# Hybrid Mamba, feed-forward and attention layer: batch 1's z products, their silu and its first scanned state moved into batch 0's feed-forward block

## What was changed

The z products of chunks 2 and 3 leave the last states of batch 0 and come into the feed-forward block. ScalarE no longer copies them and takes one silu over all, but takes the silu of each from PSUM (`z_gate`). The decays of batch 1's first state are made beside batch 0's last states (`early_decays`), into the `du` columns of batch 0's first chunk. That state's drive comes ahead of the last scan of batch 0, its scan at unit 4 of the block, and the second state's drive where the first one's was. The last state of each batch has its whole drive on VectorE. GpSimd's delta*u for chunk 3 no longer waits until four units of the block are done.

```diff
--- before.py
+++ after.py
@@ -91,11 +91,11 @@
     [("dt", 3, 0)],
     [("softplus", 2)],
     [("b3_rest", 2), ("du", 2)],
-    [("b3_mid", 2), ("b3_sub", 2), ("z", 2, 0), ("z", 2, 1), ("b3_high", 3)],
-    [("b3_low", 2)] + outs("z", 2) + [("z", 3, 0)],
-    [("z", 3, 1), ("half_turn", 0)],
-    outs("z", 3) + [("half_turned", 0), ("b3_rest", 3)],
-    [],
+    [("b3_mid", 2), ("b3_sub", 2), ("b3_high", 3)],
+    [("b3_low", 2)],
+    [("half_turn", 0)],
+    [("half_turned", 0), ("b3_rest", 3)],
+    [("early_decays", 0)],
     [("b3_mid", 3)],
 ]
 
@@ -145,7 +145,7 @@
     sum((side_use(s) for s in TURN_FIRST + ALONE), [])
     + sum((side_use(s) for n in range(NST + 4) for s in MIDWAY.get(n, []) + BESIDE[n]), []) + [("out", 0, 1)]
     + sum((side_use(s) for n in range(NST + 4, 2 * NST) for s in MIDWAY.get(n, []) + BESIDE[n]), []) + [("out", 1, 1)]
-    + [("half", 1, 1), ("half", 2, 1), ("kv", (0, 0), 2), ("half", 3, 1), ("kv", (0, 1), 2), 
+    + [("z0", NCH, 1), ("z1", NCH, 1), ("z0", NCH + 1, 1), ("half", 1, 1), ("z1", NCH + 1, 1), ("half", 2, 1), ("kv", (0, 0), 2), ("half", 3, 1), ("kv", (0, 1), 2), 
        ("half", 4, 1), ("half", 5, 1), ("out", 3, 1), ("half", 6, 1), ("half", 7, 1),
        ("half", 8, 1), ("kv", (1, 0), 2), ("half", 9, 1), ("kv", (1, 1), 2), ("half", 10, 1), ("half", 11, 1)]
 )
@@ -158,7 +158,8 @@
 
 def pool_states(q):
 
-    return tuple(sorted(POOL_STATES + EXTRA_STATES)) if q >= NCH else POOL_STATES
+    states = sorted(POOL_STATES + EXTRA_STATES) if q >= NCH else POOL_STATES
+    return tuple(states[:-1] if q % NCH == NCH - 1 else states)
 
 
 def pool_made(q):
@@ -327,6 +328,7 @@
         c_stored = sem("c_stored")
         c_loaded = sem("c_loaded")
         dA_ready = sem("dA_ready")
+        early_decay = sem("early_decay")
         B_ready = sem("B_ready")
         dbu_ready = sem("dbu_ready")
         b_loaded = sem("b_loaded")
@@ -398,8 +400,14 @@
 
             return q * NST + i * NPT + r - 1 in VISITS
 
+        def is_early(q, i, r):
+
+            return (q, i, r) == (NCH, 0, 0)
+
         def decay_of(q, i, r, h):
 
+            if is_early(q, i, r):
+                return du[:, 0, h, 0:CH]
             return ahead[:, h, :] if behind_visit(q, i, r) else ps[:, DA + h, :]
 
         def row_of_b(state_n):
@@ -407,7 +415,7 @@
             if state_n in POOL_STATES:
                 return b_rows[:, POOL_STATES.index(state_n), :]
             e = EXTRA_STATES.index(state_n)
-            return zs[:, 0, 1, e * CH:(e + 1) * CH] if e < 2 else du[:, 0, 0, 0:CH]
+            return zs[:, 0, 1, e * CH:(e + 1) * CH] if e < 2 else du[:, 0, 0, CH:]
 
         def b3_full(k):
 
@@ -627,9 +635,8 @@
                 for n in range(NST):
                     products(q, n // NPT, n % NPT)
                     beside(NST * q + n)
+            delta_u(NCH + 1)
             root(ROOTS_FIRST + 1)
-            pool.wait_ge(act_ready, FC)
-            delta_u(NCH + 1)
             normalise(2)
             normalise(3)
             for m in range(2 * NST):
@@ -681,7 +688,7 @@
 
                 if i == 4:
                     act.wait_ge(scores_ready, TILES)
-                copy_out(("half", i), [xT_of(b)[:, cols(h)]], uses=2 if i in (1, 6) else 1)
+                copy_out(("half", i), [xT_of(b)[:, cols(h)]], uses=2 if i == 6 else 1)
 
             def step(name, k, *args):
 
@@ -698,6 +705,8 @@
                     copy_out(("turn", k), [xT_of(b)[:, cols(k)]])
                 elif name == "half_turned":
                     half_turned(k)
+                elif name == "early_decays":
+                    early_decays()
                 elif name in ("x_out", "z_out"):
 
                     h = args[0]
@@ -774,7 +783,8 @@
                     if not (q == 0 and is0(i) and r == 0):
                         act.wait_ge(h_ready, k + (h - 1))
                     s.activation(ps[:, DA + h, :], delta[:, b, h, c * CH:(c + 1) * CH], ACT.Exp,
-                                 scale=a_sb[:, h, bass.ds(i * NPT + r, 1)]).then_inc(dA_ready, 1)
+                                 scale=a_sb[:, h, bass.ds(i * NPT + r, 1)])\
+                        .then_inc(dA_ready, EH + 1 if (q, i, r, h) == (NCH, 0, 1, 0) else 1)
                     if c == 0 and not (is0(i) and r == 0):
 
                         sl = (2 * r + h - 2) % SLOTS
@@ -809,6 +819,14 @@
                     ins = s.activation(xn[:, t, :], x_of(b)[:, t, :], ACT.Identity, scale=rstd[:, t:t + 1], bias=shift[:, t:t + 1])
                 if p:
                     ins.then_inc(xn_ready, 1)
+
+            def early_decays():
+
+                act.wait_ge(side_copied, DONE["dt1", NCH])
+                act.wait_ge(dbu_ready, STEPS)
+                act.wait_ge(pool_dbu_ready, pool_made(1))
+                for h in range(EH):
+                    s.activation(decay_of(NCH, 0, 0, h), delta[:, 1, h, 0:CH], ACT.Exp, scale=a_sb[:, h, 0:1]).then_inc(early_decay, 1)
 
             def last_states(q):
                 for j in range(STEPS - 2, STEPS):
@@ -848,6 +866,14 @@
                         whole_turns(units[n])
                     if n == 0 and groups[0] < 6:
                         silu_sin_tables()
+
+            def z_gate(k, h):
+
+                w = FIRST[f"z{h}", k]
+                if (k, h) == (NCH, 0):
+                    act.wait_ge(mamba_added, NCH)
+                act.wait_ge(side_filled, w + 1)
+                s.activation(zs[:, 1, h, cols(k)], ps[:, BANK[w], :], ACT.Silu).then_inc(side_copied, 2 if (k, h) == (NCH, 0) else 1)
 
             def kv_copy(b, h, j):
                 dst = (kT(b)[:, cols(h)], flat(vt[:, h * HT:(h + 1) * HT, :]))[j]
@@ -906,12 +932,16 @@
                 if n == 1:
                     act.wait_ge(side_copied, DONE["z1", 1])
                     s.activation(zs[:, 0, :, cols(1)], zs[:, 0, :, cols(1)], ACT.Silu).then_inc(z_ready, 1)
-                elif n == 3:
-                    s.activation(zs[:, 1, :, :], zs[:, 1, :, :], ACT.Silu).then_inc(z_ready, 1)
                 elif n == 2:
                     step("b3_low", NCH + 1)
+                elif n == 3:
+                    z_gate(NCH, 0)
+                    z_gate(NCH, 1)
                 elif n == 4:
+                    z_gate(NCH + 1, 0)
                     half_turned(1)
+                elif n == 6:
+                    z_gate(NCH + 1, 1)
             ffn((0, 1), aside)
             exp_tables()
             act.wait_ge(q_ready, 2 * FC)
@@ -919,7 +949,8 @@
                 q, n = NCH + m // NST, m % NST
                 if n == 0:
                     act.wait_ge(du_ready, q + 1)
-                decays(q, n // NPT, n % NPT)
+                if m:
+                    decays(q, n // NPT, n % NPT)
                 if m == NST:
                     last_states(q - 1)
                 if m == 0:
@@ -1132,7 +1163,10 @@
                         dve.wait_ge(pool_dbu_ready, pool_made(q) + pool_states(q).index(i * NPT + r) + 1)
                     else:
                         dve.wait_ge(dbu_ready, k + (h + 1))
-                    dve.wait_ge(dA_ready, k + (h + 1))
+                    if is_early(q, i, r):
+                        dve.wait_ge(early_decay, h + 1)
+                    else:
+                        dve.wait_ge(dA_ready, k + (h + 1))
                     if not (q == 0 and is0(i) and r < 2):
                         dve.wait_ge(prod_ready, k + (h + 1 - SLOTS))
                     initial = 0.0 if c == 0 else state[:, bass.ds(i * (2 * NPT) + (2 * r + h), 1)]
@@ -1150,7 +1184,7 @@
                     scan(q, i, r)
                 if i * NPT + r < NST - 1:
                     drive(q, i + (r + 1) // NPT, (r + 1) % NPT)
-                elif q % NCH < NCH - 1:
+                elif q < 2 * NCH - 1:
                     first_drive(q + 1)
                 if q % NCH and i * NPT + r == 1:
                     gate(q - 1)
@@ -1161,7 +1195,10 @@
 
                 b, c = q // NCH, q % NCH
                 dve.wait_ge(y_added, STEPS * (q + 1))
-                dve.wait_ge(z_ready, min(q + 1, NCH + 1))
+                if b:
+                    dve.wait_ge(side_copied, DONE["z1", q])
+                else:
+                    dve.wait_ge(z_ready, q + 1)
                 for h in range(EH):
                     v_.tensor_tensor(y2[:, h, :], ps[:, YY + h, :], zs[:, b, h, c * CH:(c + 1) * CH], ALU.mult).then_inc(y2_ready, 1)
 
@@ -1347,14 +1384,17 @@
                     half_normalise(1)
                 elif (n, j) == (6, 0):
                     half_norm(2)
+                elif (n, j) == (4, 1):
+                    scan(NCH, 0, 0)
                 elif (n, j) == (9, 0):
-                    first_drive(NCH)
+                    drive(NCH, 0, 1)
             ffn((0, 1), aside)
             half_norm(3)
 
             for m in range(2 * NST):
                 q, n = NCH + m // NST, m % NST
-                scan_state(q, n // NPT, n % NPT)
+                if m:
+                    scan_state(q, n // NPT, n % NPT)
```

(15 more changed lines are left out.)

## What the kernel has to compute

```python
# x: (2, 1024, 128); D_MODEL 128, E_INNER 256, N_STATE 16, D_FF 512
def mamba(hidden, ...):
    x = rmsnorm(hidden, norm_w)
    x_in, z = split(x @ W_in)
    x_act = silu(causal_dwconv(x_in, conv_w))
    dt_lr, Bm, Cm = split(x_act @ W_x)
    delta = softplus(dt_lr @ W_dt + b_dt)
    # scan over the sequence, for 256 channels x 16 states
    h = exp(delta * A) * h + (delta * x_act) * Bm ;  y = sum_n h * Cm
    y = (y + x_act * D_param) * silu(z)
    return hidden + y @ W_out

def ffn(x):
    hidden = x @ W1 + b1
    q = hidden + (cos(theta) * w_real + sin(theta) * w_imag) * w_imag * sin(theta + hidden * 0.1) * 0.1
    return relu(q) @ W2 + b2

x = x + mamba(layernorm(x))
x = x + ffn(layernorm(x))
x = x + attention(layernorm(x))     # softmax over the queries
x = x + ffn(layernorm(x))
```

## Where the time went without the edit

| what | value |
|---|---|
| median of three runs | 412.88 us (412.05 to 413.51) |
| the profiled execution: its time, its span | 412.16 us, 410.3 us |
| VectorE, GpSimd, ScalarE busy | 353.7, 248.6, 259.5 us |
| TensorE matmul busy | 358.4 us |
| GpSimd product with C, L583, one | 1293 ns |
| GpSimd half drive, L592, one | 1271 ns |
| VectorE half drive, L1122, one | 676 ns |
| VectorE scan, L1139, one | 1203 to 1265 ns |
| ScalarE decay, L776, one | 690 ns |
| batch 0's feed-forward block | about 147 to 178 us of the span |
| granted TensorE clock from 163 to 178 us, from 185.4 to 275 us | 0.73, 1.00 |

### Profiler output for the unedited kernel

One profiled execution on the slowest core, in us unless ns is written; L12 is line 12 of the kernel. 1 busy time (PEld: TensorE's weight loads), 2 busy tenths in 40 slices (PEclk: granted clock), 3 DMA queues, 4 the chain that ended last, 5 costly groups with the idle time before them and its releaser, 6 DMA issues. The chain is left out here.

```text
span 410.3 us, 4893 instructions
## 1 busy us (share of the span) xinstructions
PE 358.4 (87%) x1402; PEld 208.4 (51%) x1402; DVE 353.7 (86%) x613; ACT 259.5 (63%) x464; POOL 248.6 (61%) x241
## 2 busy tenths in 40 slices
PE   1949989999997996868999989999898997999984
PEld 1314434443532444553455446654666665677864
DVE  5799997999999887689999999999978997555774
ACT  2466899667687576647666656466776775635671
POOL 6228988887999961349999958898931410003100
PEclk9969999999999998889999999999999999999998
DMA  6435443549042156201122285000000000000001
GB/s 172 123 143 141 152 154 110 154 130 186 25 153 103 52 144 154 70 0 53 54 100 79 78 179 128 2 0 2 0 0 1 28 0 27 0 2 0 2 0 51
DMA packets 20634, 30.26 MB, mean 74 GB/s; under 512 B 2496, under 2 KB 7424, under 8 KB 20608
## 3 DMA queue, kind: packets, MB, share of 16 engines
q1 hardware_dynamic: 20608, 29.95, 25.7%
HBM read 28.64 MB, written 1.31 MB: 73 GB/s over the span
## 5 line engine op out<-in xcount | busy, mean ns | idle before, releaser
L583 POOL TENSOR_TENSOR prod<-hs,c_all 128x512 f32<-128x512 f32 x128 | 162.3, 1293 | 29.3 <-DVE hs L1139 25.3
L1560 PE MATMUL ps<-prod,ident 128*128 128x512 f32 x256 | 122.9, 598 | 2.7 <-POOL prod L583 1.2
L776 ACT ACTIVATE ps<-delta,a_sb 128x512 f32<-128x512 f32 x124 | 84.9, 690 | 46.1 <-DVE hs L1139 45.1
L535 POOL TENSOR_TENSOR rstd<-var_eps,minus_half 128x4 f32<-128x4 f32 (+1 forms) x15 | 17.1, 1142 | 103.0 <-DVE var_eps L1005 95.9
L1139 DVE TENSOR_TENSOR_SCAN hs<-ps,state,dbu 128x512 f32<-128x512 f32 x62 | 75.8, 1265 | 1.4 <-ACT ps L776 0.7
L1139 DVE TENSOR_TENSOR_SCAN hs<-ps,dbu 128x512 f32<-128x512 f32 x64 | 74.4, 1203 | 2.8 <-ACT ps L776 2.2
L1560 PEld LDWEIGHTS ps<-prod,ident 128*128 128x128 f32 x256 | 47.0, 190 | 52.7 <-issue 32.1
L1122 DVE TENSOR_TENSOR dbu<-ps,du 128x512 f32<-128x512 f32 x94 | 61.1, 676 | 3.6 <-PE ps L1554 3.4
L1628 PE MATMUL ps<-w_sb,u 128*128 128x128 f32 x256 | 38.3, 299 | 10.1 <-DVE u L1214 10.0
L1628 PEld LDWEIGHTS ps<-w_sb,u 128*128 128x128 f32 x256 | 35.4, 209 | 21.2 <-DVE u L1214 17.4
L1554 PE MATMUL ps<-b,bsel 128*128 128x512 bf16 x64 | 24.9, 389 | 20.0 <-DVE dbu L1122 18.3
(11 more groups left out here) (153 smaller groups left out, 472.8 us busy)
## 6 DMA issues: line engine op xcount, KB each, us to landing
c_all<-bc_scratch SPq DMA_DIRECT2D x32, 512.0 KB, 3.7
b_rows<-bc_scratch SPq DMA_DIRECT2D x4, 1280.0 KB, 12.4
b_rows<-bc_scratch SPq DMA_DIRECT2D x4, 512.0 KB, 5.3
zs<-bc_scratch SPq DMA_DIRECT2D x4, 256.0 KB, 4.3
out_dram<-x_tok SPq DMA_DIRECT2D x4, 256.0 KB, 2.3
x_tok<-ttn_a_hidden_states_dram SPq DMA_DIRECT2D x2, 256.0 KB, 2.8
hs<-in_L_attn_a_conv_w_dram SPq DMA_DIRECT2D x1, 512.0 KB, 4.4
x_tok<-ttn_a_hidden_states_dram SPq DMA_DIRECT2D x1, 512.0 KB, 3.8
```

The source lines that it names most:

```text
L583: g.tensor_tensor(prod[:, sl, :], hs[:, sl, :], c_row, ALU.mult).then_inc(prod_ready, 1)
L776: s.activation(ps[:, DA + h, :], delta[:, b, h, c * CH:(c + 1) * CH], ACT.Exp, scale=a_sb[:, h, bass.ds(i * NPT + r, 1)]).then_inc(dA_read ...
L1560: mm(ps[:, YY + h, :], ident[:, :], prod[:, (2 * r + h) % SLOTS, :], start=is0(i) and r == 0, stop=True, skip_group_check=True).then_inc(y ...
```

## Expected

The limit was said to change: GpSimd at batch 0's end, engines waiting in turn in the block, VectorE never idle and GpSimd gapless in batch 1's scans. 412.9 + 0.7 (block) - 1.8 (lead) = 411.8 us, range 409.6 to 414.2.

## On the chip

New time over old: 1.0065, so slower.

The changed kernel takes 415.58 us (median of 8 runs, 414.09 to 416.55) against 413.19 us for the kernel before (median of 8, 412.05 to 414.59), 2.4 us more. The ratio is 1.0065, interval 1.0046 to 1.0084. The profiled execution took 416.41 us with a span of 414.6 us. It lies in the upper part of its runs, and that of before (412.16 us) in the lower part of its own, so the two traces differ by 4.3 us of span, and their difference is not taken as the size of the effect.

A forecast was written before the change was run, and what follows sets the result against it.

The forecast's parts named there:

- the 3.6 us taken off VectorE at the start of batch 1: Batch 1's start: VectorE has 3.6 us less work, but GpSimd's start at 185.41 us doesn't move ahead.
- GpSimd still ends at the same time in batch 0: End of batch 0: 1.3 us off GpSimd, about 0.7 and 1.3 us onto VectorE cancel; GpSimd ends near 150 us.
- the z work left a stretch where it cost nothing: End of batch 0: z products and copies ran beside a busy GpSimd, so taking them out brings nothing.
- the early scan fits into VectorE's idle 3 us: Feed-forward block: the 2.33 us scan fits the 3.00 us gap before the fifth unit's subtraction.
- the z work in the block: Feed-forward block: silu ahead of the turned half's copy and of a later unit, about 0.6 us each, perhaps half hidden.
- the clock term: Feed-forward block: the added matmuls may keep TensorE's clock up, worth up to 0.9 us.
- a lead of 1.8 us kept in batch 1: Batch 1's first states: VectorE's lead is cut to 1.8 us, counted as 1.8 us off the time.
- state 5: Batch 1: GpSimd's product ends at 197.75 us; the scan half needing it began near 199.56 us, capping the lead.
- The rival named in the prediction: Block's head: GpSimd's 2.35 us product holds off the first subtraction, giving 414.1 us or above; no separate chance given.
- Read too widely: Batch 1's scans: VectorE is never idle, and GpSimd runs without a gap from 185.41 us.

## Review

### Why the prediction was wrong

The forecast was 411.8 us, 1.1 us faster, with 414.2 us as the upper end; measured were 415.58 us, 2.4 us slower. The cause has two parts, and each was shown by taking it away. The z products and their silus lengthen the feed-forward block: with them back beside batch 0's last states, and everything else kept, the kernel took 412.76 us (0.9993 of the kernel before: the loss of 2.4 us is gone and 0.2 us gained). And the 3.6 us taken off VectorE at the start of batch 1 gain nothing, because GpSimd's products begin only behind its second normalisation: with its first two products between the two normalisations, and the z work still in the block, the kernel took 412.63 us; with both edits 409.46 us, 0.9917 of the kernel before.

- **Right: GpSimd still ends at the same time in batch 0.** Moving the last half drive off it and the first drive of batch 1 onto VectorE were said to cancel. Its last product of batch 0 ended 19.70 us behind its product delta*u of chunk 2, which stands ahead of every difference, against 19.53 us before. The times below that are called late or early are counted from the same instruction.
- **Right: the z work left a stretch where it cost nothing.** Putting it back there, with the early scan kept, cost nothing: GpSimd's last product of batch 0 then ended 19.22 us behind that instruction. That GpSimd's work covers it there is argued from its rows and not tested apart.
- **Right: the early scan fits into VectorE's idle 3 us.** It took 2.33 us in the gap, and 1.13 us of the wait were still left behind it.
- **Wrong in size: the z work in the block.** It was booked at +0.7 us, from two silus of 0.6 us, perhaps half hidden, and up to 0.9 us back from TensorE's clock. These terms don't add up to 0.7 us: half hidden and without any help of the clock they give +0.6 us, with all of it -0.3 us. It measured 2.1 us: GpSimd's first product of batch 1 was late by 2.59 us with the z work in the block and by 0.45 us without it. By the medians, each against the kernel before, it was 2.6 us: 2.4 us above with the z work in the block, 0.2 us below without it. The sum left out that ScalarE takes its instructions in order: before its first silu it stood idle 2.32 us for TensorE's z product, which began only at 158.26 us, behind the projection and unit 0's second matmuls, and the sine of unit 2 stood behind that silu. VectorE's step on that sine began 161.91 us into the span behind a wait of 1.28 us. The Trainium skill, "PSUM — Partial Sum Buffer", section "Engine vs sequencer instructions", says that ScalarE's queue is strictly first in, first out; this trace agrees. With that sine ahead of the silus the wait fell to 0.30 us, but the block became only 0.16 us shorter, since unit 3 waited instead. So the order explains where the first delay arose, and not the whole 2.1 us.
- **Wrong in size: the clock term.** Where the next two units' large products run, the granted clock rose only from 0.50 (161 to 167 us before) to 0.69 (163.5 to 169 us after), and they took 3.44 us against 3.77 us: 0.3 us where up to 0.9 us was named. The gain is not steady: in the four other kernels with the z work in the block these matmuls took 3.58, 3.66, 3.68 and, in one execution at a granted clock of 1.00, 2.08 us; in the two with the z work put back they took 3.77 us, as before the change.
- **Wrong, the step that turned the sign: a lead of 1.8 us kept in batch 1.** It was right that GpSimd's start stands behind the normalisation and moves with it. But the prediction capped the lead at one later place, state 5, and not where it is met first. The scan of state 2 waited 0.84 us for the first product, since only four slots are there. TensorE waited 3.16 us for that product, and its granted clock from 190 to 194 us was 0.50 (1.2 GHz), where it had been 1.00 from 184 to 188 us. The four summing matmuls took 3.75 us against 2.15 us before. The row of B for state 4 stood behind them, and VectorE waited 2.64 us for it. ScalarE was held by the same matmuls: its copy of a turned half, with the decays of state 3 behind it, waited 5.24 us for TensorE, and the first of these decays ended only at 196.03 us, 0.45 us ahead of the scan that needs it. By these rows an earlier row of B alone would have given at most that 0.45 us, an estimate. What share of the wait comes from the half clock, and what share from the late product itself, no run shows. At the first row maximum of the attention, VectorE's step behind state 5's scan, nothing was left of the lead: with the z work back, the kernel was 0.64 us behind the kernel before there and GpSimd's first product 0.45 us, and its time was 0.2 us below the kernel before, where the prediction had a lead of 1.8 us. With GpSimd's first two products early, the stretch from its first product behind the normalisations to that row maximum fell from 15.24 to 12.28 us.
- **The rival named in the prediction was not the cause, though its time came near.** It said that GpSimd's delta*u product at the head of the block holds off VectorE's first subtraction, 414.1 us or above. The subtraction ended within 0.2 us of its old place: it began at 150.02 us, and by its end at 151.51 us the product begun at 150.91 us had not held it off; the product took 2.82 us, where it takes 2.35 us in the kernel before. Only the first relu was stretched, from 0.49 to 1.02 us. With the product waiting as before, the kernel took 415.73 us, just as slow, but there the product met the early scan (4.44 us instead of 2.33 us), so that run alone doesn't clear it. The kernel with the z work put back does: the product stands at the head there too, and it took 412.76 us.
- **Read too widely, without effect on the forecast.** In batch 1's scans VectorE was said never to be idle and GpSimd to run without a gap. In the kernel before that holds for VectorE up to 229 us and for GpSimd up to 237 us of the span; up to 300.7 us VectorE is idle for 1.8 us in all, and GpSimd waits 6.4 us for scans.

TensorE in the kernel before, at the same work (its timeline, and its granted clock in the column PEclk, third from the right):

```profile
186.94 2.15 PE L1560 MATMUL ps<-prod,ident 128*128 128x512 f32 x4
```

```profile
186.00:190.00 4.00, 3.27 (x11) 1.60 (x12) 4.00 (x5) 3.15 (x9) 4.00 (x4) 1.00 0.00 0
```

The kernel after, the same two views where the lead is lost:

```profile
190.21 3.75 PE L1600 MATMUL ps<-prod,ident 128*128 128x512 f32 x4 [3.16 <-POOL prod L591]
193.75 1.06 PE L1502 MATMUL ps<-ident,xn 128*128 128x128 f32 x4
194.60 0.63 PE L1594 MATMUL ps<-b,bsel 128*128 128x512 bf16 x1
```

```profile
186.00:190.00 4.00, 0.84 (x6) 0.37 (x4) 3.35 (x4) 2.48 (x6) 3.74 (x8) 0.94 0.00 0
190.00:194.00 4.00, 3.79 (x6) 1.60 (x7) 2.45 (x2) 0.00 (x0) 4.00 (x5) 0.50 0.00 0
```

ScalarE's timeline of the same kernel there, and then where the block is first delayed:

```profile
194.85 0.59 ACT L681 COPY xnT<-ps 128x512 f32<-128x512 f32 x1 [5.24 <-PE ps L1502]
195.33 0.70 ACT L785 ACTIVATE ps<-delta,a_sb 128x512 f32<-128x512 f32 x1
```

```profile
159.41 0.60 ACT L876 ACTIVATE zs<-ps 128x512 f32<-128x512 f32 x1 [2.32 <-PE ps L1562]
160.18 0.60 ACT L876 ACTIVATE zs<-ps 128x512 f32<-128x512 f32 x1 [0.18 <-PE ps L1562]
160.68 0.68 ACT L846 ACTIVATE sbuf_<-ps,b_turns 128x512 f32<-128x512 f32 x1
161.25 0.63 ACT L855 ACTIVATE delta<-s2buf 128x512 f32<-128x512 f32 x1
```

TensorE's z product that the first silu waited for:

```profile
158.26 1.89 PE L1562 MATMUL ps<-xnT,win_sb 128*128 128x512 f32 x4
```

The second chain is in these rows: two silus, a bias step and only then the sine that VectorE waits for, although its input had been ready since 160.2 us. Left open is how the z work and the rest of the change add up: the z work alone, on the kernel before, took 413.62 us (1.0022, 0.65 us more), which is less than the 2.1 us that its trace shows at the block's end. With the rest alone 0.2 us below the kernel before and both together 2.4 us above it, 1.9 us of the loss are shown only for the two together. That each of the two edits above gives its part back does not depend on this.

### What to carry to other kernels

Work moved into an engine's idle time is free only if what it waits for is ready and nothing urgent stands behind it on the same in-order engine: ask not how long the gap is, but what the moved instruction waits for. It also takes its own time from whatever stands behind it: here a better order took away the first wait and shortened the block by only 0.16 us. Taking work off the busiest engine ahead of a pipeline gained nothing here while the next engine of that pipeline started at the same time as before; move the start of the consumer too, which turned a loss of 2.4 us into parity, and without the z work into a gain of 3.2 us. A lead can be capped at the first slot or row that it meets, so follow it state by state from the start.

### What the runs showed of the hardware

- A scan whose two inputs both lie in SBUF and a GpSimd product held each other up. With the product beside it the early scan's two halves took 4.44 us instead of 2.33 us (2.1 us more, nearly the product's own 2.35 us), and the product 3.19 us. The Trainium skill, "SBUF — State Buffer", section "SBUF: two separate sides", says that a VectorE operation with two SBUF inputs and a GpSimd operation that reads SBUF take one shared pair of ports for a whole instruction each; these rows agree with that. Batch 1's next scans, with their decays in PSUM, ran at 2.33 us beside GpSimd's products.
- TensorE fell to half its clock beside a wait: with 3.16 us without work up to 190.21 us, its granted clock was 0.94 from 186 to 190 us and 0.50 from 190 to 194 us, and four matmuls took 3.75 us that take 1.88 us at full clock. In three other kernels that waited 3.14 us at this place the clock from 190 to 194 us was 0.64, 0.57 and 0.63. An engine that VectorE had not waited for in the kernel before so became one that it did wait for.
